# A kernel of four layers on one core: GpSimd's attention products in eight instructions instead of four, and new orders of all engines

## The chip, the cores and the metric

The kernel runs on one core of a Trainium2 chip. The metric is the device time of one execution in microseconds (us); the median of three runs of the kernel before is 1289.68 us, and the runs lie between 1289.52 and 1290.12. The engines have short names here: PE (TensorE; PEld its weight loads), DVE (VectorE), ACT (ScalarE), POOL (GpSimd) and SP (SyncE, which issues the DMAs).

## What is computed

The input x has 8 batches of 512 tokens with 128 numbers each. Four layers follow each other, and each result is `x = layernorm(x + layer(x))`:

```python
x = _layernorm(x + _L0_attn_ref(x, ...))   # A: gated delta rule over time, then a gated MLP
x = _layernorm(x + _L0_ffn_ref(x, ...))    # B: attention among 16 heads of one token, then 8 experts
x = _layernorm(x + _L1_attn_ref(x, ...))   # C: gated linear attention over time
x = _layernorm(x + _L1_ffn_ref(x, ...))    # D: softmax attention over 512 tokens, 8 heads
```

The change touches the attention of layer B, in which the 16 heads (16 x 8 numbers) of a single token look at each other:

```python
att = jnp.einsum('bthd,btgd->bthg', q, k) / np.sqrt(HD)   # 16 x 16 per token
att = jax.nn.softmax(att, axis=-1)
out = jnp.einsum('bthg,btgd->bthd', att, v).reshape(b, t, D)
```

## The kernel before

A batch of 512 tokens is four tiles of 128 tokens, which lie on the 128 partitions. Each layer is a stream (A, B, C, D) with buffers and PSUM banks of its own (psA to psD), and each stream takes the 8 batches one after the other. The streams work at the same time on different batches: while D works on batch b, C works on b + 1, and A and B on b + 2 or so. Semaphores tie the steps of all engines together.

What an engine does, and in which order, is written out by hand as a string for each engine (PE_ORDER, ACT_ORDER, DVE_ORDER, POOL_ORDER, SP_ORDER). Each letter lets the stream of that name make its next step on that engine; S stands for steps of the setup. On SP, L is a load of x, K the spill and reload of a batch's q and k (stack), and O a store. A step ends at a `yield` in the stream's function. An engine works through its string strictly in this order: a step that waits for a semaphore holds up all letters behind it. The strings of the engines give a batch 37 letters of A, 17 of B, 17 of C and 78 of D on PE.

The steps on PE that matter here, counted from 0 in each batch:

- A: 8 to 19 build a triangular inverse in six levels; 20 to 30 are the eleven chunk steps (resid, delta and state, chunk after chunk, each waiting for DVE or ACT); 31 is outT, 32 the product with Wo, 33 a turn (transposes of four tiles), 34 to 36 the gated MLP.
- B: 0 a turn, 1 to 4 the q, k, v of the four tiles, 5 the turn of attn_tok (which needs the attention of all tiles), 6 the product with Wo, 7 a turn, 8 the router with the first of eight expert steps, 9 to 15 the others, 16 empty.
- C: 0 to 4 turn and projections, 5 to 12 the eight decay levels, 13 to 15 the state and output, 16 the product with Wo. After each level's product DVE multiplies by the decay (L1185, L1187, L1189) and copies under a mask (g_attnT, L999). After step 16 follow two norms (y3, then xn and x5) on DVE, POOL and ACT.
- D: 0 the turn of xn, 1 the projections of q, k and v, 2 to 33 the 32 score products whose row maxima DVE takes (L1237), 34 to 41 the maxima, 42 to 73 the scores again with the exponential on ACT, 74 to 77 the output. D's step 0 of the next batch waits for the end of this one (ln_mv[5]) and for xn of C.

Between D's steps 1 and 2 lies a round trip: ACT and POOL split q and k into three bf16 parts (L658, L663), SP writes them to memory (L465) and reads them back in another layout as q_stack and k_stack with twelve DMAs (L469), for which step 2 waits.

In stream B, for each tile j, POOL multiplies each head of q with each head of k (`queries_with_keys`, L603), DVE sums over d (L1085), takes the maximum and subtracts it (L1087, L1089), ACT takes the exponential, POOL multiplies by v (`probabilities_with_values`, L613), and DVE sums (L1101) and divides (L1104). A product has 2048 elements for each partition and is given as four instructions of 512 on two buffers (prod); only the last of them tells its semaphore. POOL does tiles 0 and 1, first q with k and then probabilities with v, and then tiles 2 and 3.

Of the kernel before, what the change touches and what calls it, by code (L numbers as in the profile page):

```python
# [25 lines left out]
NH1, HD1 = 16, 8  # L26
# [18 lines left out]
POOL_CHAINED = {"a": 5, "b": 5, "c": 8, "d": 4}  # L45

PE_ORDER = (
    "SAAAAASAAAAAAAAAAAAAAAAAAAAAAAAAAAAAAAAABABBABABAAAAAAAAAAAAAAAABABAAAAAAABAABABABABBBBBABAACCACCCCC"
    "ABCABBABABCCAACAAAAAACAACAAAAACACBABACAACABAABABAAAABABBDBBDABBAACCADDDCCDDDCDDDCDDDDADDBDABDDDADBAD"
    "DDBCDDDDDADDADDACDDDAABDADDDCDDDCADDADDDCADDADDDDDCADDDADDCADDADDCDDCDDADCADDCADDDABDABADAADABABABAD"  # L50
    "AADABBBBBBABAACDDDCADDDCCDDDCDDDDDDDDADDBDADDDBADDDACBDDBDDDDAACADDDBAADDDCDDADDDDADDACDDDDDADDACDDA"
    "DDADDCDDADCADDDDCADDDADDADDACDABCADBACADACBABAABABABABBBDBBDAACCACACCCDDDDDDDDDDABCADDDBADDDABBDCDDD"
    "BDDDDDDDDDDDADAADDDDDDDDAADDCADDDDADCADDDDADDADDCADDADDCADDADDCADDDADDDADDCDACADACADACBDABDAAAAABABB"
    "DBBDABBABBABADDDCDDCDDDDDDCDDDCDDDADCDDADDDCDDADDBDABBDDDADAACDDDADDDCDDBBDDCDDADDACDDDDADDCADDADDDA"
    "DDDDADDADDADDCADDADDCDADACDACAACADCADABBAAAAAABBDBDABABBABBABBDDDDDDDDDDDDADDADDDADDDCADDCDDCDDBDCDB"
    "DDADADCACDDDBDDBCBDADCDADDADDCADDADDDCADDADDDDCADDADDCADDADDCADDDADDDDACDADCADADACABCADBDAAAAABABBDB"
    "BDABBABBABADDDCDDCDDDDCDDCDDDBDCDDBDCDDBCDDDCDDDCDDBCDDDDCDDDBDDCDDDDDDDDCDDDDDDCDDCDDDDDCDDDCDDDDDD"
    "DDDDDDDDDBDBDBBBBBBBDDDBBDDBDDDDDDDDCDDCDDDCDDDCDDDCDDDDDDDDCDDDDCDDDDCDDDDCDDDCDDDCDDDCDDDDDCDDDCDD"
    "CDDDCDDDCDDDDDDDDDDDDDDDDDDDDDDDDDDDDDDDDDDDDDDDDDDDDDDDDDDDDDDDDDDDDDDDDDDDDDDDDDDDDDDDDDDDDD"
)  # L60
ACT_ORDER = (
    "ASAAAAAAAAAAAAAAAAAAAAAAAAAAAABABABAAAAAABAABAAABABAABABABABBAAAAAABACCCCAABABABAAAAABAAABAAABABAACB"
    "ABCBABCABAACADADDADDABACCCCAABABABAAAAAAAADDDADDDDDBDDADDBDDDADDDDDDDADDDDDADDBDDCDDBDDADCDDDDDABCAD"
    "BBBACDADBADDDADAAABACCCCAABABABAAAAAAAADDDADDDDDBDDBDDADDDDDDDADDDDADDDBDDDADBDDDDADDDDDDDACBDABCBBA"
    "DBCAAACDADDABADDCCACCAABABABAAAAAAAADDDDDDDBDADDDDBDDADDDDDADDDDADDBDDADDBDDADDDDDDDDCADDCABDBACBAAB"
    "DABCDADDADDAABCAACBCACBAAAABAAAAADDDDDDDDDDDDADDDDBDDADDBDDADDDDDDDADDDDADDBDDADDDBDCACADBACBADABABC"
    "DABDDADDAAAAAAAABABCACBCBACAAADDDDDDDDADDBDDADDBDDDADDDDDDADDDDADDBDDADDDBDDDDCADDDACBDABCBAABDABCDA"
    "DDADDAABCACBCBCBDDDDDDDDDDBDDDDDDBDDDCDDDDDDDCDDDDDDDDDDDBDDDCDBDCBDDBDDBDDBBBCCCCDDDDDDDDDDDDDDDDDD"
    "DDDDDDDDDDDCDDDDDCDDDDDDDCDCDDDDDDDDDDDDDDDDDDDDDDDDDDDDDDDDDDDDDDDDDDDDDDDDD"
)  # L70
DVE_ORDER = (
    "AASASSAAAAAAAAAAAAAAAAAAABBAABBBABABBABABABABABBBABAABAAAAAABBBBBABBBBBBAACACCCCBBAABBCBACBABBABABCA"
    "BCABABBBACBACABAACAABCABABBBABBBBDBBAACADDDDDDCDDDDDDDCDDDBDDDADADDDDDADDDDDDDCDACBABBBCABCABBBCABCA"
    "BCBACBBBABACDABACADABAABBBDABBBBBBBAADDDCADDDDDDDDDDDDDDDDDCDDDBAADDDDDDDDADCDBCBABBABABBCBACBACBACB"
    "CABBBACABDACABADACBABABBCBABBBBBBDAACACDDDDDDDCDDDCDDDBAADDDDBDDDDDDDDDDADDDDDBDBBACABACBBBABCABCABC"
    "ABBBACABACADACABDAACABBBBBBDBBABBABADDDDDDDDDDDDDDDDDDDDCCDDDDDAAADDDDDDDCDABCABCBBCBACBABBBABCABCAB"
    "CABBABACADBACADABACABBBDBBABBABBABDDDDDDDDDDDBDDDDDDDADDADDDDDACDDDDDDDCDBACBBCBABCABCABBBCABCABCABC"
    "ABABBACABDACABDAACABBBBBBDBBABBABADDDDDDDCDDDDDDDDCDDCDDDCDDDCDDBCDDDDDDDCDBCBBBCBCBBBCBCBBCDBBBBDBD"
    "BBBBBBBBDDBBDDDBDDDDDDDDDDDDDCDDDDDDDDDDDDDDCDCCCCCCCCCCDCDDDDDDDDDDDDDDDDDDDDDDDDDDDDDDDDDDDDD"
)  # L80
POOL_ORDER = (
    "ASASAAAAABBBABBBBBBBBBABCAAABBBABBBBBBBBBCCADDDDBDCAAABBBABBBBBBBCBBCDDDDADDBCAAABBBABBBBBBBBBDCCABD"
    "DCDDDAAABBBBABBBBBBCBBDCADDDDDBACAABBABBBBBBBBCDBBCADDDDDAAABCBBABBBBBBBBCBBDCADDDDDBACBBBBBBBBCBBCD"
    "BBDDDDDBCCCDDDDDDD"
)
SP_ORDER = (
    "LLLKOLKOLKOLKOLKOKOKOKO"
)

INPUTS = [  # L90
# [55 lines left out]
def build(nc, x_dram, w, out_dram, parts_dram):  # L146
    with ExitStack() as ctx:
# [271 lines left out]
        def prod_qk(j):  # L419
            return prod[:, j % 2, :].rearrange("p (h g d) -> p h g d", g=NH1, d=HD1)  # L420

        def prod_pv(j):
            return prod[:, j % 2, :].rearrange("p (h d g) -> p h d g", d=HD1, g=NH1)
# [64 lines left out]
        def _(pool):  # L488
# [95 lines left out]
            def stream_b(b):  # L584
# [9 lines left out]
                def queries_with_keys(j):  # L594

                    pool.wait_ge(qkv_done.sem, qkv_done.at(b, j + 1))
                    if j >= 2:
                        pool.wait_ge(pv_used.sem, pv_used.at(b, j - 1))
                    q = qkv[:, j, 0, :].rearrange("p (h o d) -> p h o d", o=1, d=HD1).broadcast_to([P, NH1, NH1, HD1])
                    k = qkv[:, j, 1, :].rearrange("p (o g d) -> p o g d", o=1, d=HD1).broadcast_to([P, NH1, NH1, HD1])  # L600
                    for h in range(0, NH1, NH1 // 4):
                        some = slice(h, h + NH1 // 4)
                        last = gp.tensor_tensor(prod_qk(j)[:, some], q[:, some], k[:, some], ALU.mult)  # L603
                    last.then_inc(qk_done.sem, 1)

                def probabilities_with_values(j):

                    pool.wait_ge(prob_done.sem, prob_done.at(b, j + 1))
                    v = qkv[:, j, 2, :].rearrange("p (o d g) -> p o d g", o=1, d=HD1).broadcast_to([P, NH1, HD1, NH1])
                    p = score[:, j].rearrange("p h (o g) -> p h o g", o=1).broadcast_to([P, NH1, HD1, NH1])  # L610
                    for h in range(0, NH1, NH1 // 4):
                        some = slice(h, h + NH1 // 4)
                        last = gp.tensor_tensor(prod_pv(j)[:, some], p[:, some], v[:, some], ALU.mult)  # L613
                    last.then_inc(pv_done.sem, 1)

                for t in range(0, NT, 2):
                    for step in (queries_with_keys, probabilities_with_values):
                        for j in (t, t + 1):
                            step(j)
                            yield  # L620
# [983 lines left out]
```

## Time and profile before

| | before |
|---|---|
| median of three runs | 1289.68 us |
| the profiled execution, its own time | 1292.91 us |
| span of the profiled execution | 1291.2 us |
| PE busy | 949.1 us (74%) |
| DVE busy | 846.9 us (66%) |
| POOL busy | 601.5 us (47%) |
| ACT busy | 531.5 us (41%) |
| granted clock of PE, mean | 0.857 of full speed |

The page gives the busy time of each engine, the chain of work that ended last, and the costliest groups of instructions. With four interleaved streams the busy shares are averages; waits and the timeline tell what holds an engine at a place. The timeline merges alike instructions: "x24" in a row are 24 instructions, and the idle time and its releaser stand in brackets.

### The profile page before, as it was taken

The page shows a single profiled execution, that of the slowest core. Times are in us where ns is not written, and L with a number is a line of the kernel's source. Part 1 is how long each engine was busy: PE and PEld are TensorE (multiplying, and loading weights), DVE is VectorE, ACT ScalarE, POOL GpSimd, SP SyncE. Part 2 cuts the span into 40 slices and gives each one's busy share as a digit, 9 for nine tenths or more (in the row PEclk, how much of TensorE's full clock was granted, in tenths as well). Part 3 has the DMA queues.
Part 4 walks back from the last instruction along what each step waited for, and adds up shares of the span by engine and source line. Part 5 has one row for each costly group of instructions (what it writes and reads, how often), then busy time and mean ns, then how long its engine had stood idle before and what let it go on. Part 6 is the DMA issues. An engine that isn't in the chain of part 4 may idle for free.

```text
span 1291.2 us, 15594 instructions
## 1 busy us (share of the span) xinstructions
PE 949.1 (74%) x5256; PEld 640.9 (50%) x5289; DVE 846.9 (66%) x1831; ACT 531.5 (41%) x1386; POOL 601.5 (47%) x669
## 2 busy tenths in 40 slices
PE   0774667678678968797788788878887676778285
PEld 0552455566355736574466556664665343444221
DVE  0211676885699558984797579958996797474060
ACT  1203224215445533456245555445445245135225
POOL 9002764764456533836464528643755267211200
PEclk9786699898899788998789989987999887679558
DMA  4000000001300130004000400040003100400500
GB/s 91 1 1 8 1 1 9 1 1 37 46 1 1 39 51 1 1 9 79 3 1 1 85 6 1 2 81 10 1 2 66 16 1 9 73 1 1 82 0 9
DMA packets 32320, 26.75 MB, mean 21 GB/s; under 512 B 5040, under 2 KB 30192, under 8 KB 32240
## 3 DMA queue, kind: packets, MB, share of 16 engines
q1 hardware_dynamic: 32240, 25.75, 11.3%
q8 instruction: 42, 0.69, 0.2%
q14 instruction: 38, 0.31, 0.1%
HBM read 17.35 MB, written 8.39 MB: 20 GB/s over the span
## 4 chain that ended last, share of the span: by engine, by line
PE 39%; DVE 26%; ACT 9%; DMA 8%; issue 7%; POOL 6%; SPq 4%; DVEq 0%; another core or an unknown queue 0%; ACTq 0%; POOLq 0%
PE psA L1277 14%; PE psD L1277 12%; PE psC L1277 7%; DVE neg_max L1237 6%; DMA k_stack<-parts 5%; PE psB L1277 3%; SPq L469 3%; DVE attn_tok L1101 2%; DVE score L1085 2%; DVE decay L1189 2%; DVE space_c L1187 2%; POOL prod L603 2%; DVE space_a L999 2%; DMA parts<-qk_part 2%; ACT space_d L688 1%
## 5 line engine op out<-in xcount | busy, mean ns | idle before, releaser
L603 POOL TENSOR_TENSOR prod<-qkv 128x512 f32<-128x512 f32 x128 | 169.9, 1360 | 98.7 <-DVE qkv L1078 85.7
L1237 DVE TENSOR_REDUCE neg_max<-psD 128x1 f32<-128x512 f32 x256 | 157.4, 683 | 82.9 <-PE psD L1277 82.8
L613 POOL TENSOR_TENSOR prod<-score,qkv 128x512 f32<-128x512 f32 x128 | 162.1, 1304 | 69.7 <-ACT score L688 69.6
L1277 PE MATMUL psD<-k_stack,q_stack 96*128 96x512 bf16 x256 | 105.6, 469 | 89.7 <-DMA k_stack<-parts 75.2
L688 ACT ACTIVATE space_d<-psD 128x512 f32<-128x512 f32 x256 | 142.3, 596 | 69.3 <-PE psD L1277 59.0
L550 POOL TENSOR_TENSOR var_eps<-mv,eps_ln 128x4 f32<-128x4 f32 x32 | 6.5, 202 | 272.9 <-DVE mv L988 272.9
L1277 PE MATMUL psC<-space_c 128*128 128x128 f32 x608 | 94.1, 297 | 43.3 <-DVE g_attnT L999 37.4
L1277 PEld LDWEIGHTS psC<-space_c 128*128 128x128 f32 x608 | 83.6, 206 | 57.7 <-DVE decay L1189 43.1
L1277 PE MATMUL psA<-space_a 128*128 128x128 f32 x576 | 88.5, 309 | 27.8 <-DVE space_a L999 24.5
L1277 PEld LDWEIGHTS psD<-k_stack,q_stack 96*128 96x128 bf16 x256 | 26.3, 107 | 161.1 <-DMA k_stack<-parts 77.4
L1277 PEld LDWEIGHTS psA<-space_a 128*128 128x128 f32 x576 | 81.1, 219 | 34.6 <-DVE space_a L999 15.0
L1277 PE MATMUL psD<-q_stack,k_stack 128*128 128x512 bf16 x223 | 76.8, 387 | 20.7 <-ACT space_d L688 14.2
L1277 PE MATMUL psB<-experts,hTB 128*128 128x256 f32 x256 | 78.2, 446 | 2.8 <-DVE acc L1151 1.7
L1151 DVE SCALAR_TENSOR_TENSOR acc<-psB,mix,acc 128x128 f32<-128x128 f32 x256 | 70.2, 344 | 14.6 <-PE psB L1277 13.5
L1085 DVE TENSOR_REDUCE score<-prod 128x256 f32<-128x2048 f32 x32 | 72.7, 2273 | 2.6 <-POOL prod L603 2.6
L688 ACT ACTIVATE q_stack<-psD 32x512 bf16<-32x512 f32 x64 | 33.4, 582 | 99.4 <-PE psD L1277 99.3
L1101 DVE TENSOR_REDUCE attn_tok<-prod 128x128 f32<-128x2048 f32 x32 | 72.2, 2256 | 0.5 <-POOL prod L613 0.5
L1277 PE MATMUL psD<-space_d,v_aug 128*32 128x512 f32 x512 | 66.7, 603 | 1.2 <-issue 0.3
L688 ACT ACTIVATE join_p<-psA 128x256 f32<-128x256 f32 x48 | 18.6, 388 | 115.6 <-PE psA L1277 115.3
L1277 PEld LDWEIGHTS psD<-q_stack,k_stack 128*128 128x128 bf16 x256 | 23.2, 99 | 82.2 <-ACT space_d L688 76.2
L1277 PEld LDWEIGHTS psB<-experts,hTB 128*128 128x128 f32 x256 | 52.7, 223 | 18.9 <-DVE acc L1151 9.8
L688 ACT ACTIVATE space_a<-psA 128x512 f32<-128x512 f32 x56 | 33.4, 600 | 68.7 <-PE psA L1277 62.6
(267 smaller groups left out, 2120.2 us busy)
## 6 DMA issues: line engine op xcount, KB each, us to landing
parts<-qk_part SPq DMA_DIRECT2D x16, 384.0 KB, 2.4
q_stack<-parts SPq DMA_DIRECT2D x48, 128.0 KB, 4.5
k_stack<-parts SPq DMA_DIRECT2D x48, 128.0 KB, 7.8
x_in<-in_L_attn_x SPq DMA_DIRECT2D x8, 256.0 KB, 2.8
out<-y SPq DMA_DIRECT2D x8, 256.0 KB, 2.3
experts<-in_L_ffn_We SPq DMA_DIRECT2D x1, 512.0 KB, 8.5
w_L_attn_Wq<-in_L_attn_Wq SPq DMA_DIRECT2D x2, 64.0 KB, 2.2
w_L_attn_Wk<-in_L_attn_Wk SPq DMA_DIRECT2D x2, 64.0 KB, 2.1
```

The source lines that it names most:

```text
L469: sp.dma_start(to[n * HD2:(n + 1) * HD2, :, :], parts_dram[i, :, part, :].rearrange("(h d) t -> d h t", d=HD2)).then_inc(stacked.sem, 16)
L603: last = gp.tensor_tensor(prod_qk(j)[:, some], q[:, some], k[:, some], ALU.mult)
L613: last = gp.tensor_tensor(prod_pv(j)[:, some], p[:, some], v[:, some], ALU.mult)
L688: return nc.scalar.activation(out, in_, func, **more)
L999: return ve.copy_predicated(half_columns(out, l, h), mask, half_columns(source, l, h))
L1085: ve.tensor_reduce(score[:, j], prod_qk(j), AX.X, ALU.add).then_inc(dve_b.sem, dve_b.inc())
L1101: ve.tensor_reduce(attn_tok[:, j], prod_pv(j), AX.X, ALU.add).then_inc(pv_used.sem, 1)
L1151: ve.scalar_tensor_tensor(out=acc[:, j, :], in0=psB[:, n % 2, (2 * i + e) * D:(2 * i + e + 1) * D], scalar=mix[:, j, first + e:first + e + ...
L1187: ve.tensor_tensor(pairs(flat_k, m)[:, :, 0, :], pairs(flat_k, m)[:, :, 0, :], blocks[:, :, 1, :].broadcast_to([P, many, m]), ALU.mult)
L1189: ve.tensor_tensor(decay[n][:, :], blocks[:, :, 0, 0], blocks[:, :, 1, 0], ALU.mult).then_inc(decayed.sem, 1)
L1237: ve.tensor_reduce(neg_max[:, j, h:h + 1], bank(psD, n % 3), AX.X, ALU.max, negate=True).then_inc(max_done.sem, 1)
L1277: return pe.matmul(out, lhsT, rhs, start=start, stop=stop)
```

## The change

Both products of POOL go over 16 / 8 = 2 heads at a time instead of 4, so a product is eight instructions of 256 elements. All five order strings are replaced; each keeps its number of letters of every stream. Two of the strings are shown in part: PE_ORDER's third to seventh line, and SP_ORDER.

```diff
 PE_ORDER = (
...
-    "DDBCDDDDDADDADDACDDDAABDADDDCDDDCADDADDDCADDADDDDDCADDDADDCADDADDCDDCDDADCADDCADDDABDABADAADABABABAD"
-    "AADABBBBBBABAACDDDCADDDCCDDDCDDDDDDDDADDBDADDDBADDDACBDDBDDDDAACADDDBAADDDCDDADDDDADDACDDDDDADDACDDA"
-    "DDADDCDDADCADDDDCADDDADDADDACDABCADBACADACBABAABABABABBBDBBDAACCACACCCDDDDDDDDDDABCADDDBADDDABBDCDDD"
-    "BDDDDDDDDDDDADAADDDDDDDDAADDCADDDDADCADDDDADDADDCADDADDCADDADDCADDDADDDADDCDACADACADACBDABDAAAAABABB"
-    "DBBDABBABBABADDDCDDCDDDDDDCDDDCDDDADCDDADDDCDDADDBDABBDDDADAACDDDADDDCDDBBDDCDDADDACDDDDADDCADDADDDA"
...
+    "DDDCDDDCDDDACDABCBAACDDBDDDACDDDCDDDADCDDACDDDADDADDDADDDDDADDDADDDDDDDADDADDADADADABDABADAAABAABABA"
+    "ABAABABBBBBAADDDACDDACDDCDDCDDDCDDCDDACACDACADDCADDCDDDCDDBDDBDDDDACABBDDDACBDDDADDCADDCDDACDDADDDDA"
+    "DDDDADDDADDDDDADDDDDDADADDADDADADADABADABAADAAAABABABBBBABABBABADDDCDDCDDCDDDDCDDACDDCDACDABCADDCDAD"
+    "CBDDCDDDABCDDDDDDABCDDDACBDDDCDDADDADDCDDACADDDDADDDDADDDDDADDDADDDDDDDADDADDADADADBDAAABADAAABAABAA"
+    "BABBBBBABABADCDDCACDDCDDCDDCDDDCDADDACDDDCBDDACDDDDADBCDADDDDDDBBACABDDCDDDADDDADDDCDDADDCDDDCDDACDD"
...
 SP_ORDER = (
-    "LLLKOLKOLKOLKOLKOKOKOKO"
+    "LLKLOKLOKLOKLOKLOKOKOKO"
 )
...
@@ -598,8 +598,8 @@
                         pool.wait_ge(pv_used.sem, pv_used.at(b, j - 1))
                     q = qkv[:, j, 0, :].rearrange("p (h o d) -> p h o d", o=1, d=HD1).broadcast_to([P, NH1, NH1, HD1])
                     k = qkv[:, j, 1, :].rearrange("p (o g d) -> p o g d", o=1, d=HD1).broadcast_to([P, NH1, NH1, HD1])
-                    for h in range(0, NH1, NH1 // 4):
-                        some = slice(h, h + NH1 // 4)
+                    for h in range(0, NH1, NH1 // 8):
+                        some = slice(h, h + NH1 // 8)
                         last = gp.tensor_tensor(prod_qk(j)[:, some], q[:, some], k[:, some], ALU.mult)
                     last.then_inc(qk_done.sem, 1)
 
@@ -608,8 +608,8 @@
                     pool.wait_ge(prob_done.sem, prob_done.at(b, j + 1))
                     v = qkv[:, j, 2, :].rearrange("p (o d g) -> p o d g", o=1, d=HD1).broadcast_to([P, NH1, HD1, NH1])
                     p = score[:, j].rearrange("p h (o g) -> p h o g", o=1).broadcast_to([P, NH1, HD1, NH1])
-                    for h in range(0, NH1, NH1 // 4):
-                        some = slice(h, h + NH1 // 4)
+                    for h in range(0, NH1, NH1 // 8):
+                        some = slice(h, h + NH1 // 8)
                         last = gp.tensor_tensor(prod_pv(j)[:, some], p[:, some], v[:, some], ALU.mult)
                     last.then_inc(pv_done.sem, 1)
 
```

As an example of how the strings are read, this is PE_ORDER between D's steps 1 and 2 of batch 1, decoded (letter, and its step in its batch):

```
before: A32 B10 B11 B12 B13 B14 B15 A33 B16 A34 A35 C0
after:  A22 A23 A24 B7 A25 A26 B8 A27 B9 A28 A29 B10 A30 A31 B11 A32 B12 B13 B14 B15 B16 A33 A34
```

## Rows read from the trace of the kernel before

**Rows 1.** Page, parts 1 and 4: busy time; the chain by line

```profile
PE 949.1 (74%) x5256; PEld 640.9 (50%) x5289; DVE 846.9 (66%) x1831; ACT 531.5 (41%) x1386; POOL 601.5 (47%) x669
...
PE psA L1277 14%; PE psD L1277 12%; PE psC L1277 7%; DVE neg_max L1237 6%; DMA k_stack<-parts 5%; PE psB L1277 3%; SPq L469 3%; DVE attn_tok L1101 2%; DVE score L1085 2%; DVE decay L1189 2%; DVE space_c L1187 2%; POOL prod L603 2%; DVE space_a L999 2%; DMA parts<-qk_part 2%; ACT space_d L688 1%
```

**Rows 2.** Windows: stretch, length, busy (x) of PE, PEld, DVE, ACT, POOL; clock

```profile
745.00:875.00 130.00, 108.66 (x655) 77.18 (x660) 102.81 (x217) 67.52 (x183) 69.97 (x74) 0.91 0.12 23
875.00:1006.00 131.00, 107.66 (x655) 74.16 (x660) 107.88 (x233) 63.60 (x164) 73.59 (x79) 0.92 0.12 21
```

**Rows 3.** Waits: who waited for whom, us in total, times, longest us

```profile
PE psD L1277 <- DMA k_stack<-parts: 75.2, 8, 20.5
...
PE psC L1277 <- DVE g_attnT L999: 37.4, 25, 3.0
```

**Rows 4.** Timeline of PE, the first and the seventh batch of stream D

```profile
307.77 0.60 PE L1282 MATMUL psD<-ident,xn 128*128 128x128 f32 x4
...
1084.36 2.37 PE L1277 MATMUL psD<-owT,xnT 128*128 128x128 f32 x8 [0.69 <-ACT xnT L688]
1088.73 1.11 PE L1282 MATMUL psB<-ident,attn_tok 128*128 128x128 f32 x4 [2.00 <-DVE attn_tok L1104]
1090.77 1.09 PE L1282 MATMUL psD<-ident,xn 128*128 128x128 f32 x4 [0.92 <-DVE mv L988]
```

**Rows 5.** Timeline of PE, from the second batch of stream D to the next

```profile
424.93 1.39 PE L1277 MATMUL psD<-owT,xnT 128*128 128x128 f32 x8
...
437.15 0.89 PE L1282 MATMUL psD<-ident,xn 128*128 128x128 f32 x4
...
442.53 1.54 PE L1277 MATMUL psD<-vwT,xnT 128*128 128x128 f32 x8
...
445.39 7.87 PE L1277 MATMUL psB<-experts,hTB 128*128 128x256 f32 x24
453.10 0.60 PE L1282 MATMUL psA<-ident,xsA 128*128 128x128 f32 x4
...
467.49 1.46 PE L1277 MATMUL psD<-k_stack,q_stack 96*128 96x512 bf16 x3 [7.35 <-DMA k_stack<-parts]
```

**Rows 6.** Timeline of PE, eleven steps of stream A alone, first and last

```profile
83.64 0.46 PE L1277 MATMUL psA<-ident,space_a 128*128 128x128 f32 x2 [0.74 <-DVE space_a L999]
...
94.67 0.80 PE L1277 MATMUL psA<-resid,space_a 128*128 128x128 f32 x2 [0.44 <-DVE resid L1045]
```

**Rows 7.** Timeline of DVE, the same steps without and with products on POOL

```profile
229.08 0.42 DVE L1187 TENSOR_TENSOR space_c<-space_c,decay 128x256 f32<-128x256 f32 x1
229.41 0.28 DVE L1189 TENSOR_TENSOR decay<-decay 128x128 f32<-128x128 f32 x1
...
243.09 1.48 DVE L1187 TENSOR_TENSOR space_c<-space_c,decay 128x256 f32<-128x256 f32 x1
244.49 1.24 DVE L1189 TENSOR_TENSOR decay<-decay 128x32 f32<-128x32 f32 x1
```

**Rows 8.** Timeline of POOL, the products beside them, and two short instructions

```profile
217.99 0.20 POOL L550 TENSOR_TENSOR var_eps<-mv,eps_ln 128x4 f32<-128x4 f32 x1 [4.05 <-DVE mv L988]
218.15 0.20 POOL L552 TENSOR_TENSOR neg_mean<-mv,minus_one 128x4 f32<-128x4 f32 x1
...
244.39 4.96 POOL L613 TENSOR_TENSOR prod<-score,qkv 128x512 f32<-128x512 f32 x4
```

**Rows 9.** Groups by form: busy us, mean ns, idle before; two DVE lines

```profile
L1187 DVE TENSOR_TENSOR space_c<-space_c,decay 128x256 f32<-128x256 f32 x56 | 45.7, 817 | 0.0
L1185 DVE TENSOR_TENSOR space_c<-space_c,decay 128x256 f32<-128x256 f32 x56 | 38.0, 678 | 19.3 <-PE psC L1277 19.3
```

**Rows 10.** Line L1187: duration min/median/max in ns

```profile
L1187 DVE TENSOR_TENSOR space_c<-space_c,decay x56: 400/420/1510, 225.0 to 1172.9; 128x256 f32<-128x256 f32 x56
```

**Rows 11.** Groups by line and form, the first product on POOL

```profile
L603 POOL TENSOR_TENSOR prod<-qkv 128x512 f32<-128x512 f32 x128 | 169.9, 1360 | 98.7 <-DVE qkv L1078 85.7 <-DVE attn_tok L1101 13.0
```

**Rows 12.** Tile prod: duration min/median/max in ns, of the second product

```profile
L613 POOL TENSOR_TENSOR prod<-score,qkv x128: 1249/1276/1698, 148.4 to 1083.4; 128x512 f32<-128x512 f32 x128
```

## What the change will do: the prediction

> **What bounds the kernel now.** I began with the page. PE is busy for 949 of 1291 us and no other engine for more, but the chain that ended last changes its engine every few microseconds: no line holds more than 14% of it, and the DMA of k_stack stands in it with 5%, the two decay lines of DVE (L1187, L1189) with 2% each [rows 1]. So four streams that hold each other up are to be read by the period of one batch, not by one engine. The period is read from the timeline of PE. Stream D opens each batch with the turn of xn. The first of them starts at 307.8, the seventh at 1090.8, which makes 783.0 / 6 = 130.5 us a batch [rows 4]. Within such a period the windows give PE 108 busy, DVE 103 to 108 and POOL 70 to 74 [rows 2]. Some 23 us of PE's time are thus idle, and the question is which waits make them.
>
> The list of waits answers: the largest on PE is the landing of k_stack, 75.2 us in eight times, 20.5 of them in one; the other seven are 54.7 / 7 = 7.8 us each. The second is the mask copy of stream C (g_attnT), 37.4 us [rows 3]. The timeline shows where the first lies. In D's second batch the projections for q, k and v end at 442.53 + 1.54 = 444.1, and the first score product, which needs the reloaded stacks, starts at 467.5 after 7.35 us idle [rows 5]. The round trip through ACT, POOL and two DMAs is 23.4 us and PE has work for 16 of it.
>
> **The new orders.** They are read by counting: a batch has 37 letters of A, 17 of B, 17 of C and 78 of D on PE, so the place of a letter in its batch is its count modulo that. Three things differ in the same way in every middle batch.
> First, between D's step 1 (projections) and step 2 (first score) PE_ORDER had 8, 12, 10, 9, 11, 9, 7 letters of other streams in batches 0 to 6; it now has 17, 23, 20, 21, 22, 21, 11. Batch 7 has none in either.
> Second, C's last step (its product with Wo, which opens the way to the next xn) stood behind D's steps 71, 77, 75, 76, 75 and 62 of the batch before; it now stands behind 47, 45, 47, 53, 45 and 50.
> Third, between D's last step and the first of its next batch there were 7, 16, 9, 11, 9, 1 letters; now there are 2, 3, 1, 2, 3, 0.
> So D used to stop while C ended, and PE then had little left for the round trip. Now D goes on at once, and the steps that stood in the pause (the chunk steps 20 to 30 of A, the experts of B) stand in the round trip.
>
> **Price of the fuller round trip.** The 23 letters of the second batch are nine chunk steps, outT, Wo, two turns, a gate with its up, and all eight expert steps with the router. Eleven chunk steps alone took 94.67 + 0.80 - 83.64 = 11.8 us with waits [rows 6]; PE's own part of one is 0.46 to 0.80, so nine are 4.1 to 9.7. Six expert steps took 7.87, eight take 10.5 [rows 5]. The rest are seven products or turns of 0.6 to 1.5 us, 9 us together as an estimate from rows 5. The sum is 23.6 with the waits covered, 29.2 with none, against 23.4 that have to be filled. So PE no longer waits for the DMA in batches 0 to 5; of the 7.8 us, 0 to 5.6 come back as waits of chunk steps that nothing covers. I take 2.8, the middle: 5.0 a batch, 30 us in six.
> **The same from D's side.** D's last product of the second batch ends at 424.93 + 1.39 = 426.3 and its next turn is at 437.15: a pause of 10.8 us [rows 5]. Where one letter stood in it, it was 1090.77 - (1084.36 + 2.37) = 4.0 us, and its end was DVE's own last statistics of D [rows 4]. So 6.8 us come free in each of the five pauses that were long, 34 us; the first score comes 0.2 to 5.8 us late, 3.0 in the middle, in six batches, 18. That leaves 16. PE is the busier side, so I take 26, nearer to its 30. What is late next is D's first score by its own order, no more by the DMA. In batch 6 the three more letters are two expert steps and an empty one, 3 us of its wait.
>
> **Price of the split: DVE.** Two inputs in SBUF make the difference. L1187 takes 0.42 us and L1189 0.28 where POOL has no product; with products on POOL they take 1.48 and 1.24, the second beside the product at 244.39 [rows 7, 8]. L1187 ranges from 400 to 1510 ns with a mean of 817 [rows 9, 10]. A stall is thus at most 1510 - 420 = 1.09 us, a little less than the distance of two product instructions, (4.96 - 1.25) / 3 = 1.24 us [rows 8, 12]: DVE waits for one instruction, not for the four of a product. For an instruction of 256 elements a straight line through 4 elements (0.16 us from start to start, [rows 8]) and 512 (1.24) gives 0.16 + 252 x 1.08 / 508 = 0.70 us; a stall is then 1.09 - 0.54 = 0.55, half. How much of it lies on the chain: each of the two lines has 2% of it, 26 us to the rounding of the page. Of L1187's, (817 - 400) / 817 is stall, 13 us; of L1189's at most 56 x 0.28 = 16 is work, so 10 are stall [rows 1, 7, 9, 10]. Half of 23 is 11.5. As C's end no longer gates D, I keep three quarters, 9 us. L1185 waits too ((678 - 400) x 56 = 15.6 us, half is 8) but is not among the chain's large lines: bounds 0 and 8 us, taken at 0.
> **Price of the split: POOL.** A product becomes 8 x 0.70 = 5.6 us instead of 4.96, and the 64 products some 39 us more. Bounds: 0, if the fixed part overlaps; 52, if an instruction pays its whole 0.20 us duration of rows 8 as a fixed part. POOL is busy 70 to 74 us of 130 [rows 2], so most of it fits; L603 has 2% of the chain [rows 1], 26 us, and an eighth of this is 3. With the second product's smaller part I take 4.
>
> The GPSIMD Engine Reference of the Trainium skill (Performance versus the Vector engine) speaks against the change: every instruction pays its dispatch by software, and one tensor_tensor of 2048 elements is given as 4497 ns. An estimate by that page and rows 8, (4 x 1.24 - 4.50) / 3 = 0.15 us for each further instruction, gives 4.50 + 7 x 0.15 = 5.6 us for eight, as the straight line does; where the change loses by it is rival four. No run shows one product in one instruction.
>
> **Sum.** Against the profiled execution's own 1292.9 us (span 1291.2 and 1.7 around it): - 26 - 3 - 9 + 4 = - 34, so 1258.9. The median of the runs, 1289.7, lies 3.2 below that execution; the prediction for a median is 1255.7, said as 1256. SP_ORDER now has each load of x (L) behind the stack (K) of a batch and no longer ahead of it, and ahead of the store (O). A load waits for xx1 of A, which now stands inside D's round trip, so in the old place it would hold up the spill; the load itself is wanted only when A starts over, after the round trip. I cost it at nothing; with that cover gone it costs one load's landing a batch. The orders of ACT, DVE and POOL make the same moves and are priced with PE's; on POOL the products of a batch still stand ahead of D's steps.
>
> **Rivals.**
> Rival one, faster still: the fill covers its own waits and the locked ops shorten every stream. Then the round trip gives 6 x 7.8 = 47, the split 9 + 8 = 17, batch 6 gives 3, POOL costs 4: 63 less, 1227. For it: 23 us of idle PE a period leave room. Against: chunk steps wait for each other and have little beside them.
> Rival two, the wait only moves: the chunk steps run with all their waits (5.6 of the 7.8), and C's levels, now packed beside D's scores on a DVE that is busy 103 to 108 of 130 [rows 2], take the other 2.2. Only the split is left, 9 - 4 = 5: 1285.
> Rival three, the split does nothing, as DVE waits for the whole run of products. Then 9 is lost: 1265. The 1.09 us against 4.96 speak against it.
> Rival four, slower: POOL becomes the wait of PE in stream B. Between B's first qkv (step 1) and the turn of attn_tok (step 5) PE_ORDER had 85 to 99 letters in batches 3 to 5 and now has 75 to 82, on average 12 fewer; at 130.5 / 149 us a letter this is 10 us less cover, and POOL needs 8 x 0.61 = 5 us more. Before, that turn is seen waiting once, 2.0 us at 1088.73 [rows 4]; how much slack the others had no row shows. The wait starts where the slack was under 15 us, and at 5.7 us a batch (34 / 6) the gain is gone; with a slack of 7 it is 8 us a batch, and 1256 + 48 = 1304. PE would hold the next turn of xn behind it. For it: the products wait for DVE's qkv before they start [rows 11], so they can't start earlier. Against: POOL is busy for little over half a period.
>
> **How the numbers follow.** Forecast 0.50 (1235 to 1275, by 0 to 5.6 us of chunk waits in six batches, +-17, and the bounds of L1185), rival one 0.12, rival two 0.16 (0.04 of it within 0.2% of 1289.7), rival three 0.04, rival four 0.18. About 0.2% is what a measurement of this kernel can tell from no change. Faster 0.50 + 0.12 + 0.12 + 0.04 = 0.78, same 0.04, slower 0.18. The range goes from 1218 to 1294; it leaves out the far part of rival one (0.04) and most of rival four (0.16).
>
> **What would show it.** The period from turn to turn of xn at about 125 us instead of 130.5; the wait of PE for k_stack near 25 us in all, nearly all of it in the last two batches; the longest L1187 near 1.0 us instead of 1.51; products at 0.70 us an instruction. A wait of PE for attn_tok of over 5 us a batch would be rival four; an unchanged maximum of L1187, rival three; chunk steps of A as PE's largest wait, rival two.

## Result, and the profile after

The changed kernel takes 1254.94 us (median of four runs, 1251.56 to 1261.63), a ratio of 0.9751 to the kernel before, with an interval of 0.9715 to 0.9787. That is 1 us from the 1256 forecast. The experiments will show that this came about by two errors of some 20 us with opposite signs. The profiled execution was the slowest of the four: 1261.63 us, with a span of 1259.9.

The page of the changed kernel, busy time and the chain by engine and by line, against [rows 1]:

```profile
PE 965.9 (77%) x5261; PEld 650.4 (52%) x5289; DVE 803.5 (64%) x1831; ACT 532.0 (42%) x1386; POOL 639.4 (51%) x925
...
PE 37%; POOL 26%; DVE 19%; ACT 9%; issue 5%; SPq 2%; DMA 2%; another core or an unknown queue 0%; DVEq 0%; ACTq 0%; POOLq 0%
PE psA L1277 14%; POOL prod L613 13%; PE psD L1277 9%; POOL prod L603 9%; PE psB L1277 6%; DVE neg_max L1237 6%; PE psC L1277 6%; DVE acc L1151 2%; ACT space_d L688 1%; DVE space_c L1187 1%; ACT xsA L688 1%; SPq L477 1%; ACT q_stack L688 1%; POOL ln_rstd L555 1%; DVE bn L983 1%
```

Of the eight landings of k_stack in the chain before, one is left, that of the last batch, and the decay lines of DVE have nearly gone from it. In their place stand POOL's products with 13% and 9%; before, L603 held 2%. POOL is busy 38 us longer.

The waits (who waited for whom, us in total, times, longest), against [rows 3]:

```profile
PE psC L1277 <- DVE g_attnT L999: 25.0, 30, 3.2
...
DVE score L1085 <- POOL prod L603: 21.2, 17, 3.0
...
PE psD L1277 <- DMA k_stack<-parts: 20.0, 1, 20.0
...
DVE attn_tok L1101 <- POOL prod L613: 8.8, 9, 2.9
```

Of the eight waits for k_stack one is left, that of the last batch, 20.0 us. The other seven, 54.7 us before, are gone. New in size are DVE's waits for the products, together 30.0 us.

The windows of two middle batches, against [rows 2], and of D's projections in its second batch:

```profile
745.00:875.00 130.00, 110.53 (x670) 76.21 (x673) 103.92 (x240) 64.06 (x167) 75.47 (x108) 0.95 0.14 23
876.00:1003.00 127.00, 110.02 (x618) 75.69 (x621) 93.02 (x208) 60.52 (x149) 76.56 (x110) 0.88 0.12 22
421.90:429.80 7.90, 7.89 (x25) 5.87 (x25) 0.01 (x1) 5.24 (x18) 4.78 (x5) 0.50 0.10 33
```

The timeline of PE (start, duration, operation, idle time before it and its releaser), against [rows 4, 5]:

```profile
291.98 1.06 PE L1282 MATMUL psD<-ident,xn 128*128 128x128 f32 x4
...
413.36 1.29 PE L1277 MATMUL psD<-owT,xnT 128*128 128x128 f32 x8
...
417.69 0.66 PE L1282 MATMUL psD<-ident,xn 128*128 128x128 f32 x4 [1.38 <-ACT xn L688]
...
427.10 2.66 PE L1277 MATMUL psD<-vwT,xnT 128*128 128x128 f32 x8
...
455.42 0.81 PE L1277 MATMUL psD<-k_stack,q_stack 96*128 96x512 bf16 x3
...
1053.83 1.09 PE L1282 MATMUL psD<-ident,xn 128*128 128x128 f32 x4 [2.22 <-DVE mv L988]
```

From D's last product to its next turn it is 417.69 - (413.36 + 1.29) = 3.0 us, where it was 10.8. The first score starts without a wait. From the end of the projections to it there are 455.42 - (427.10 + 2.66) = 25.7 us, where there were 23.4. The projections themselves ran at a granted clock of 0.50, the lower of its two levels (1.2 GHz), and the last of them took 2.66 us, where it took 1.54. The period from turn to turn is (1053.83 - 291.98) / 6 = 127.0 us, where it was 130.5 and about 125 was forecast.

The groups by form (busy us, mean ns, idle before and its releaser) of two POOL lines and two DVE lines, against [rows 9, 11]:

```profile
L603 POOL TENSOR_TENSOR prod<-qkv 128x256 f32<-128x256 f32 x256 | 188.5, 772 | 64.8 <-DVE qkv L1078 64.8
L613 POOL TENSOR_TENSOR prod<-score,qkv 128x256 f32<-128x256 f32 x256 | 180.6, 744 | 15.3 <-ACT score L688 15.3
...
L1187 DVE TENSOR_TENSOR space_c<-space_c,decay 128x256 f32<-128x256 f32 x56 | 31.9, 570 | 0.0
L1185 DVE TENSOR_TENSOR space_c<-space_c,decay 128x256 f32<-128x256 f32 x56 | 25.6, 458 | 17.1 <-PE psC L1277 16.5
```

The same two DVE lines as minimum, median and maximum in ns, against [rows 10]:

```profile
L1187 DVE TENSOR_TENSOR space_c<-space_c,decay x56: 408/420/1506, 220.8 to 1137.1; 128x256 f32<-128x256 f32 x56
...
L1185 DVE TENSOR_TENSOR space_c<-space_c,decay x56: 398/426/967, 220.5 to 1136.7; 128x256 f32<-128x256 f32 x56
```

And the timeline of POOL where it does the products of two tiles, against [rows 8]:

```profile
254.48 11.37 POOL L603 TENSOR_TENSOR prod<-qkv 128x256 f32<-128x256 f32 x16
265.82 11.38 POOL L613 TENSOR_TENSOR prod<-score,qkv 128x256 f32<-128x256 f32 x16
```

Sixteen instructions take 11.37 us, so a product takes 5.69. And there is no gap: POOL goes through four products, 22.7 us, without once waiting for DVE or ACT.

### The profile page after: what moved, and what is told of

It reads as the page before. It is cut to its first block, busy times and chain, and to the rows that moved or that the text cites. A ratio compares the mean times of both kernels' runs of the same rounds, so it can differ in the third digit from the quotient of the medians.

```text
span 1259.9 us, 15855 instructions
## 1 busy us (share of the span) xinstructions
PE 965.9 (77%) x5261; PEld 650.4 (52%) x5289; DVE 803.5 (64%) x1831; ACT 532.0 (42%) x1386; POOL 639.4 (51%) x925
## 4 chain that ended last, share of the span: by engine, by line
PE 37%; POOL 26%; DVE 19%; ACT 9%; issue 5%; SPq 2%; DMA 2%; another core or an unknown queue 0%; DVEq 0%; ACTq 0%; POOLq 0%
PE psA L1277 14%; POOL prod L613 13%; PE psD L1277 9%; POOL prod L603 9%; PE psB L1277 6%; DVE neg_max L1237 6%; PE psC L1277 6%; DVE acc L1151 2%; ACT space_d L688 1%; DVE space_c L1187 1%; ACT xsA L688 1%; SPq L477 1%; ACT q_stack L688 1%; POOL ln_rstd L555 1%; DVE bn L983 1%
## 5 line engine op out<-in xcount | busy, mean ns | idle before, releaser
L603 POOL TENSOR_TENSOR prod<-qkv 128x256 f32<-128x256 f32 x256 | 188.5, 772 | 64.8 <-DVE qkv L1078 64.8
L613 POOL TENSOR_TENSOR prod<-score,qkv 128x256 f32<-128x256 f32 x256 | 180.6, 744 | 15.3 <-ACT score L688 15.3
L1277 PE MATMUL psD<-k_stack,q_stack 96*128 96x512 bf16 x256 | 98.1, 443 | 32.2 <-DMA k_stack<-parts 20.0
L1277 PE MATMUL psC<-space_c 128*128 128x128 f32 x608 | 90.9, 289 | 34.5 <-DVE g_attnT L999 25.0
L1277 PE MATMUL psA<-space_a 128*128 128x128 f32 x576 | 84.6, 298 | 31.3 <-DVE space_a L999 28.5
L1277 PEld LDWEIGHTS psC<-space_c 128*128 128x128 f32 x608 | 78.0, 196 | 58.4 <-DVE decay L1189 36.8
L1277 PEld LDWEIGHTS psA<-space_a 128*128 128x128 f32 x576 | 77.0, 207 | 41.8 <-DVE space_a L999 19.0
L579 POOL TENSOR_TENSOR xx<-x_in,x 128x512 f32<-128x512 f32 x8 | 10.1, 1268 | 115.8 <-DVE x L1058 115.8
```

What stands on the lines that cost most here:

```text
L1277: return pe.matmul(out, lhsT, rhs, start=start, stop=stop)
```

## Experiments

A table that serves all of them cuts the span of each profiled execution at D's first and seventh turn of xn (rows of PE's timeline, as 307.77 and 1090.77 in [rows 4]). "Six batches" is the time between the two. Each row is one execution, and executions of one kernel differ by some us: that of "after" took 6.7 us more than its kernel's median, that of e2 0.4 less.

| kernel | first turn | six batches | rest | span |
|---|---|---|---|---|
| before | 307.8 | 783.0 | 200.4 | 1291.2 |
| after | 292.0 | 761.8 | 206.1 | 1259.9 |
| e1: old orders, eight | 318.6 | 761.2 | 201.0 | 1280.8 |
| e2: new orders, four | 287.1 | 749.6 | 202.8 | 1239.4 |
| e4: after, early score | 295.3 | 820.5 | 204.6 | 1320.4 |
| e5: e2 and 27 us on POOL | 292.2 | 754.3 | 206.0 | 1252.5 |
| e7: before and 27 us on POOL | 308.0 | 769.8 | 201.9 | 1279.7 |
| e12: before, setup later | 294.6 | 779.6 | 201.5 | 1275.7 |

### Each part alone: e1 and e2

e1 is the kernel before with both products in eight:

```diff
-                    for h in range(0, NH1, NH1 // 4):
-                        some = slice(h, h + NH1 // 4)
+                    for h in range(0, NH1, NH1 // 8):
+                        some = slice(h, h + NH1 // 8)
```

> The split alone: the kernel before with eight instructions of 256 elements for each product, all old orders. My theory (the orders bring most of the gain, the split 9 - 4 = 5 us): 1289.6 - 5, so 1275 to 1290. Rival 'the split is what brings it, the orders only follow': 1255 to 1265. Rival 'POOL is in the way': slower than 1290, up to 1289.6 + 39. In each case the longest L1185 should fall from 1.5 to about 1.0 us and the products take 0.68 us from start to start.

e2 is the changed kernel with the same edit backwards, so the new orders alone:

```diff
-                    for h in range(0, NH1, NH1 // 8):
-                        some = slice(h, h + NH1 // 8)
+                    for h in range(0, NH1, NH1 // 4):
+                        some = slice(h, h + NH1 // 4)
```

> The orders alone: the changed kernel with four instructions of 512 elements for each product. My theory: the orders keep their gain, 1254.9 + 5 = 1260 (1255 to 1268). Rival 'the new orders need the split' (DVE stalls twice as long on their path): 1275 to 1290. Rival 'POOL bounds the new kernel': a product is 4.86 us instead of 5.41, so 8 x 0.55 = 4.4 us a batch less, 35 us in eight: about 1220 to 1240.

Measured: e1 1282.92 us, 0.9909 (0.9883 to 0.9935); e2 1241.55 us, 0.9600 (0.9580 to 0.9621). The kernel before took 1293.58 us on their chip. So the orders alone bring 52 us, and the split, added to them, takes 13 away again (1254.94 against 1241.55). These two ran on different chips; by the ratios to the kernel before, 0.9751 and 0.9600, it takes some 19. Added to the old orders the split brings 11. By the table this is the difference of two effects: the six batches of e1 are 21.8 us shorter than before, and D's first turn comes 10.8 us later. The chain of e2 has POOL at 6%, a quarter of what it has after:

```profile
PE 48%; DVE 27%; ACT 9%; issue 6%; POOL 6%; SPq 2%; DMA 2%; DVEq 0%; another core or an unknown queue 0%; ACTq 0%; POOLq 0%
```

The waits of e2:

```profile
PE psD L1277 <- DMA k_stack<-parts: 19.6, 1, 19.6
...
DVE score L1085 <- POOL prod L603: 4.3, 4, 1.4
...
DVE attn_tok L1101 <- POOL prod L613: 0.9, 2, 0.5
```

And its groups by form:

```profile
L1187 DVE TENSOR_TENSOR space_c<-space_c,decay 128x256 f32<-128x256 f32 x56 | 35.2, 628 | 0.0
L1185 DVE TENSOR_TENSOR space_c<-space_c,decay 128x256 f32<-128x256 f32 x56 | 27.1, 484 | 17.7 <-PE psC L1277 17.1
```

Two things are to be seen. With instructions as long as before, the new orders alone bring L1187 from 817 ns to 628 and L1185 from 678 to 484: they moved C's levels away from the products. When L1187 starts, POOL is in a product in 21 of 56 cases before and in 9 in e2 (counted in the timelines of DVE and POOL). With L1189, the busy time of the three decay lines (sums over the groups by form) is 124.0 us before, 84.6 in e2 and 76.0 after; in e1 it is 107.8. So the split saves DVE 16 us in the old orders and 9 in the new ones. And it costs DVE waits: for the two products together 5.2 us in e2 and 30.0 after, 25 more; in the old orders they grow from 3.1 to 13.5 in e1, by 10. In the old orders the saving is the larger of the two, in the new ones the loss is.

The minimum, median and maximum of L1187 in e1:

```profile
L1187 DVE TENSOR_TENSOR space_c<-space_c,decay x56: 407/939/954, 233.5 to 1162.5; 128x256 f32<-128x256 f32 x56
```

The longest has fallen from 1510 ns to 954, but the median has risen from 420 to 939: a stall is half as long and meets more of the instructions. Of the 56, 31 now start while a product runs, where it was 21. The mean fell from 817 only to 709 ns.

### Is it the round trip: e4

e4 is the changed kernel with D's first score put back, in batches 0 to 5, to where it stood before, 8 to 12 letters behind the projections. One of the lines:

```diff
-    "BABBBBBABABADCDDCACDDCDDCDDCDDDCDADDACDDDCBDDACDDDDADBCDADDDDDDBBACABDDCDDDADDDADDDCDDADDCDDDCDDACDD"
+    "DBABBBBBABABACDDCACDDCDDCDDCDDDCDADDACDDDCBDDACDDDDADBCDADDDDDDBBACABDDCDDDADDDADDDCDDADDCDDDCDDACDD"
```

> One step moved: the changed kernel, with D's step 2 (the first score product) in PE_ORDER of batches 0 to 5 as close behind step 1 as it was before (8, 12, 10, 9, 11, 9 letters instead of 17 to 23), all else as it is. My theory (PE's wait for the landing of k_stack is on the path): the wait comes back with 7 to 12 us in each of the six batches and the time rises by 30 to 60 us: 1285 to 1315. Rival 'the wait only moved, something else sets the period': the wait is seen in the list but the time stays within 5 us, 1250 to 1260.

Measured: 1314.3 us, 1.0168 (1.0131 to 1.0204), 59 more than after. The wait is back, in its place:

```profile
PE psD L1277 <- DMA k_stack<-parts: 75.5, 7, 18.8
```

and in the timeline of PE of e4:

```profile
460.76 0.61 PE L1277 MATMUL psD<-k_stack,q_stack 96*128 96x512 bf16 x1 [9.24 <-DMA k_stack<-parts]
```

55.5 us of wait more make 59 us of time by the medians (54 by the ratios), and the table has all of it between the first and the seventh turn. In these orders a wait of PE for the round trip is paid in full. Why the kernel is slower even than the one before was not tried; all else of its orders is new.

### The first letters: e12

The strings also begin differently: PE's "SAAAAASA" is now "AAAASASA". The setup step S that waits for the last weights stood ahead of A's first steps and now stands behind four of them. I had not read this ahead of the result. e12 is the kernel before with this alone:

```diff
-    "SAAAAASAAAAAAAAAAAAAAAAAAAAAAAAAAAAAAAAABABBABABAAAAAAAAAAAAAAAABABAAAAAAABAABABABABBBBBABAACCACCCCC"
+    "AAAASASAAAAAAAAAAAAAAAAAAAAAAAAAAAAAAAAABABBABABAAAAAAAAAAAAAAAABABAAAAAAABAABABABABBBBBABAACCACCCCC"
```

> One letter moved: the kernel before, with the first S of PE_ORDER (which waits 32.4 us for the last weights) behind four steps of A as in the change, and the second S behind one more A. Theory 'part of the change's gain is made at the start, and the prediction overlooked it': the first products of POOL start at 125.3 instead of 135.6, and the time falls by up to 10 us, 1280 to 1286. Rival 'a later wait takes it up' (the old orders wait for something else in the first batches): within 3 us of the kernel before.

Measured: 1281.56 us, 0.9933 (0.9909 to 0.9957), 9 us less than the 1290.95 of its chip. The start of PE's timeline in e12:

```profile
18.95 1.09 PE L1282 MATMUL psA<-ident,xsA 128*128 128x128 f32 x4 [18.95 <-ACT xsA L688]
...
32.03 0.42 PE L1295 MATMUL psC<-ident,w_L_ffn_Wdown 128*64 128x128 f32 x1 [2.46 <-DMA experts<-in_L_ffn_We]
```

The same start in the kernel before:

```profile
32.43 0.39 PE L1295 MATMUL psC<-ident,w_L_ffn_Wdown 128*64 128x128 f32 x1 [32.43 <-DMA experts<-in_L_ffn_We]
```

There the whole of PE waited 32.43 us for the weights. In e12 A is under way at 18.95, and D's first turn comes 13 us earlier.

### The length of the instructions in the new orders: e3, e6, e8

The changed kernel with both products in sixteen (e3), two (e6) and one (e8); in e3:

```diff
-                    for h in range(0, NH1, NH1 // 8):
-                        some = slice(h, h + NH1 // 8)
+                    for h in range(0, NH1, NH1 // 16):
+                        some = slice(h, h + NH1 // 16)
```

in e6:

```diff
-                    for h in range(0, NH1, NH1 // 8):
-                        some = slice(h, h + NH1 // 8)
+                    for h in range(0, NH1, NH1 // 2):
+                        some = slice(h, h + NH1 // 2)
```

and in e8:

```diff
-                    for h in range(0, NH1, NH1 // 8):
-                        some = slice(h, h + NH1 // 8)
+                    for h in range(0, NH1, NH1):
+                        some = slice(h, h + NH1)
```

> The same split once more: the changed kernel with sixteen instructions of 128 elements for each product. By a line through 0.676 us (256) and 1.214 (512) one takes 0.41, a product 6.5 instead of 5.4 us, 8.8 us a batch more on POOL; a DVE stall falls from 0.54 to 0.27. My theory of the prediction (POOL fits beside the rest): 1250 to 1262. Rival 'POOL bounds the new kernel' (the chain after has 22% of POOL's products): 7 to 8 batches x 8.8, so 1310 to 1325.

> The split undone further: the new orders with two instructions of 1024 elements for each product. By the line through 0.676 and 1.214 us one takes 2.29, a product 4.58 instead of 4.86, 2.2 us a batch less, 18 in eight. Theory 'POOL bounds the new orders': 1224 to 1238, less what the longer DVE stalls (up to 2.2 us) take. Rival 'the stalls of DVE weigh as much': 1242 to 1260.

> One instruction of 2048 elements for each product in the new orders. By the same line 4.44 us a product, 0.42 less than with four, 3.4 us a batch; a DVE operation with two inputs in SBUF that meets it may wait up to 4.3 us. Theory 'POOL bounds the new orders': 1215 to 1235. Rival 'the stalls of DVE weigh as much': 1250 to 1290.

| instructions a product | us | ratio, interval | POOL busy | longest L1185, ns |
|---|---|---|---|---|
| 1 (e8) | 1291.64 | 0.9989 (0.9960 to 1.0019) | 562.5 | 4722 |
| 2 (e6) | 1279.35 | 0.9871 (0.9813 to 0.9930) | 577.0 | 2568 |
| 4 (e2) | 1241.55 | 0.9600 (0.9580 to 0.9621) | 601.2 | 1509 |
| 8 (after) | 1254.94 | 0.9751 (0.9715 to 0.9787) | 639.4 | 967 |
| 16 (e3) | 1342.77 | 1.0380 (1.0322 to 1.0437) | 711.8 | 4306 |

With longer instructions DVE's stalls grow, with shorter ones POOL's time, and four stands at the bottom. Down to eight the longest stall falls with the instruction. With sixteen it does not. The timeline of POOL in e3:

```profile
269.79 10.80 POOL L603 TENSOR_TENSOR prod<-qkv 128x128 f32<-128x128 f32 x26
```

and of DVE:

```profile
276.83 4.04 DVE L1089 TENSOR_TENSOR score<-score,score_max 128x256 f32<-128x256 f32 x1
```

L1089 takes 0.42 us at its shortest; here it ends at 280.87, when POOL's run has just ended (280.59). It waited for what was left of the run, not for one instruction of 0.45 us. Its mean in e3 is 1916 ns, against 737 before.

### The price of POOL's time: e5 and e7

In e5 (new orders) and e7 (the kernel before) the products stay at four, and POOL clears an unused tile ahead of each product, 64 times 0.415 us from start to start, 26.6 us:

```diff
+        spare = sb("spare", [P, 430], BF16)
...
+                def spend():
+                    if spared.n:
+                        pool.wait_ge(spared.sem, spared.n)
+                    gp.memset(spare[:, :], 0.0).then_inc(spared.sem, spared.inc())
...
+                    spend()
                     for h in range(0, NH1, NH1 // 4):
```

> The price of POOL's time by itself, without the split: the new orders with four instructions of 512, and ahead of each product POOL fills a spare tile that nobody reads, about 0.45 us (the split's own cost is 0.55 us a product). Theory 'POOL bounds the new orders': 64 x 0.45 = 29 us more than the new orders with four (1241.6), so 1258 to 1272; the rest of the split (shorter DVE stalls) then gives back 1241.6 + 35 - 1254.9 = 22. Rival 'POOL fits beside the rest, the split loses at the hand-overs between POOL and DVE': 1241 to 1247.

> The same spare fill in the kernel before (old orders, four instructions). Theory 'POOL bounds only the new orders': up to 10 us over the kernel before; the gain of the split alone, 10.7 us, is then that of the shorter stalls with little taken from it. Rival 'POOL's time is on the path in either order': 25 to 35 us over the kernel before, and the shorter stalls give some 40.

The timeline of POOL in e5:

```profile
256.84 0.45 POOL L599 MEMSET spare<- 128x430 bf16 x1
257.25 4.94 POOL L611 TENSOR_TENSOR prod<-qkv 128x512 f32<-128x512 f32 x4
262.98 0.46 POOL L599 MEMSET spare<- 128x430 bf16 x1 [0.79 <-ACT score L697]
263.40 5.20 POOL L622 TENSOR_TENSOR prod<-score,qkv 128x512 f32<-128x512 f32 x4
```

Measured: e5 1251.68 us, 0.9656 (0.9609 to 0.9703), 10 us more than e2 by the medians and 7 by the ratios (4 against the ratio of e11, the repetition of e2 below). That is 0.15 to 0.38 us for each us of POOL. The split adds 639.4 - 601.2 = 38 us to POOL; at that price this is 6 to 14.5 us of its 13 to 19. In the table e5 and the changed kernel lose alike against e2 outside the six batches: 5 us ahead of them and 3 behind. So POOL's time costs without any split. It is a net price, since DVE stalls less in e5 too (L1187 has a mean of 512 ns there and 628 in e2).

e7: 1282.41 us, 0.9910 (0.9875 to 0.9945), 11 less than the 1293.18 of its chip. The total is what the split brought in e1, with instructions that are as long as before. PE's wait for the mask copy fell as in e1 (37.4 before, 24.9 in e1); the row of e7, where L1008 is L999 of before:

```profile
PE psC L1286 <- DVE g_attnT L1008: 24.6, 22, 3.4
```

and L1187 (L1196 in e7) went to nearly the mean of e1, 709 ns:

```profile
L1196 DVE TENSOR_TENSOR space_c<-space_c,decay 128x256 f32<-128x256 f32 x56 | 39.3, 702 | 0.0
```

So a gain of 11 us can be had in the old orders without shorter instructions. The two kernels do not come by it alike, though. In e7 the stalls are as long as before, and fewer instructions meet one: POOL is in a product at 15 of 56 starts of L1187, where it was 21 before and is 31 in e1. And by the table e7 gains 13 us in the six batches and nothing ahead of them, where e1 gains 22 and loses 11. What the shorter instructions are worth by themselves in the old orders is not shown.

### Which product: e9, e10, and e2 again as e11

e9 has the first product (q with k) in eight and the second (probabilities with v) in four; e10 the other way round; e11 is e2 on their chip. The edit of e9 (that of e10 is the same at the first product, and that of e11 is e2's):

```diff
                     p = score[:, j].rearrange("p h (o g) -> p h o g", o=1).broadcast_to([P, NH1, HD1, NH1])
-                    for h in range(0, NH1, NH1 // 8):
-                        some = slice(h, h + NH1 // 8)
+                    for h in range(0, NH1, NH1 // 4):
+                        some = slice(h, h + NH1 // 4)
```

> New orders, the first product (q with k, L603) in eight instructions, the second (probabilities with v, L613) in four. C's decay levels, where DVE still stalls, lie beside the first products; the second end the attention. Theory 'POOL's time costs 0.38 us for each us wherever it is spent': half of the split's 13 us, 1248 against 1241.6 (four, four) and 1254.9 (eight, eight). Rival 'only the second product is at the end of the chain, and the first profits from shorter stalls': 1236 to 1243, a version better than both kernels.

> New orders, the first product in four instructions, the second in eight. Theory 'POOL's time costs the same wherever': 1248. Rival 'only the second product is at the end of the chain': 1252 to 1258, the whole loss of the split.

> The new orders with four instructions once more, on the same chip as the two mixed versions, as their measure: 1241.6 and within 5 us of it by every theory.

Measured, with 1287.79 us before: e9 1239.29 us, 0.9621 (0.9567 to 0.9676); e10 1254.49 us, 0.9750 (0.9696 to 0.9804); e11 1240.52 us, 0.9626 (0.9579 to 0.9673). The split of the first product costs nothing, that of the second costs all, 14 us. DVE's waits in e10:

```profile
DVE score L1085 <- POOL prod L603: 7.1, 6, 2.4
...
DVE attn_tok L1101 <- POOL prod L613: 6.7, 7, 2.1
```

and in e9:

```profile
DVE score L1085 <- POOL prod L603: 14.2, 12, 3.0
...
DVE attn_tok L1101 <- POOL prod L613: 0.5, 1, 0.5
```

In e9 DVE waits more in all, 14.7 us against 13.8, and yet that kernel is faster. The difference is in what PE waits for. In e10:

```profile
PE psB L1282 <- DVE attn_tok L1104: 5.8, 3, 3.5
...
PE psD L1282 <- ACT xn L688: 5.7, 4, 2.0
```

The wait for attn_tok is 2.4 us in e11 and 1.7 in e9, that for xn, ahead of D's turn, 0.4 and 1.0. In the changed kernel they are 7.4 and 6.5 us, in e2 2.6 and 0.4. Where the second comes from is seen in the timelines of POOL, ACT and PE of e10:

```profile
902.81 11.23 POOL L613 TENSOR_TENSOR prod<-score,qkv 128x256 f32<-128x256 f32 x16
914.00 0.20 POOL L640 TENSOR_TENSOR var_eps<-mv,eps_ln 128x4 f32<-128x4 f32 x1
...
916.70 0.35 POOL L651 TENSOR_TENSOR ln_shift<-neg_mean,ln_rstd 128x4 f32<-128x4 f32 x2
...
917.08 1.65 ACT L688 ACTIVATE xn<-space_c,ln_shift,ln_rstd 128x128 f32<-128x128 f32 x4 [1.54 <-POOL ln_shift L651]
...
918.79 0.75 PE L1282 MATMUL psD<-ident,xn 128*128 128x128 f32 x4 [2.03 <-ACT xn L688]
```

C's last norm (L640 to L651) stands right behind two second products in POOL's string. It starts when they end, ACT makes xn with it, and D's turn on PE waits for xn. At this place in e11 the two products take 10.04 us, and the turn waits 0.37 us.

These waits are not the whole of the loss. The span of e10 is 12.1 us longer than that of e11. PE is idle for 5.8 us of this; for the other 6.3 its instructions, equal in number, are busy longer (963.0 us against 956.7), at a mean granted clock of 0.858 against 0.869. Whether the lower clock follows from the waits was not tried.

The best kernel seen is thus the new orders with the second product in four; whether the first is in four or eight can't be told apart (e9 and e11). It is some 3.8% faster than the kernel before, and some 1.2% faster than the changed one.

## Why the prediction was right or wrong

**The round trip: right in its mechanism, a little short.** PE's wait for k_stack was forecast at 25 us in the last two batches; it is 20.0, in the last alone. The pause was forecast at 4.0 us; it is 3.0. The work between the projections and the first score was forecast at 23.6 to 29.2 us; it is 25.7. That the projections would run at the lower level of the clock (2.66 us for one that took 1.54 [rows 5]) was not foreseen. Batch 6 got four more letters (11 against 7), not three, and its wait is gone, not 3 us shorter. The period was forecast at about 125 us; it is 124.9 in e2 and 127.0 with the split. Forecast for the round trip were 26 us in the six batches. e2, without the split, has 783.0 - 749.6 = 33 there. How much of them is the round trip and how much the 39 us by which C's decay lines became shorter was not separated; the forecast had given that second effect of the orders no term. e4 shows that the wait alone is worth its full length in the new orders.

**The start: not priced.** D's first turn comes 20.7 us earlier in e2. The prediction read the strings only between D's steps and counted the middle batches; the first letters were in the diff and were not read. e12 shows 13 of these 20.7 us in its profile and 9 us in its median. Where the rest comes from was not tried.

**The split on DVE: the stall right, the sum wrong.** The stall at its longest was forecast to fall from 1.09 to 0.55 us; the longest L1185 fell from 1.50 to 0.97, by 0.53. The step that failed is "Half of 23 is 11.5", with the three quarters kept of it. It takes as given that the same instructions meet a stall, and that the orders leave the stalls where they were. Neither holds: in e1 the stalled part of L1187 fell from 417 to 309 ns of mean, by a quarter, and in the new orders the split took its mean only from 628 to 570 ns, 3 us of busy time. L1185, taken at nothing, fell by 1 to 2 us of busy time in either order. The longest L1187 was forecast near 1.0 us and stayed at 1.51. The trace of the changed kernel shows why:

```profile
727.82 1.51 POOL L590 TENSOR_TENSOR x<-x,r_L_ffn_bo 128x512 f32<-128x512 f32 x1
728.11 1.51 DVE L1187 TENSOR_TENSOR space_c<-space_c,decay 128x256 f32<-128x256 f32 x1
```

POOL has instructions of 512 elements outside the products, which the change leaves as they are, and both L1187 of 1.5 us (this one and one of 1.50 at 854.33) stand beside such an instruction.

**The split on POOL: the size right, the price wrong.** An instruction at 0.70 us and 5.6 us a product were forecast; it is 0.71 and 5.69, and POOL is busy 38 us longer where 39 were forecast. The failed step is the price of 4 us, "an eighth of" the chain's 2%. A share of the chain does not price more work: POOL has 6% of it in e2 and 26% with eight instructions, for 38 us of its time. The runs give 6 to 14.5 us by the price of e5, and 14 by e10, all of it for the second product's 19 us on POOL; the first product's 19 cost nothing (e9).

This is in part rival four's mechanism, at some 14 us and not the 52 that it was given (4 and 48 more). DVE's sum waits for the second product, and PE's wait for attn_tok grew, to 5.8 us in e10 and 7.4 after, but in eight batches and not in each of them. The other part stands in no rival: C's last norm is behind the second products on POOL, and PE's wait for xn grew from 0.4 us to 5.7 in e10 and 6.5 after. The estimate of 5.6 us for eight instructions by the Trainium skill's GPSIMD Engine Reference (Performance versus the Vector engine) is borne out by the 5.69 us, and its 4497 ns for one instruction of 2048 elements by the mean of 4544 ns for L603 in e8. The conclusion drawn from it, that the finer cut loses, holds in the new orders from four instructions to eight. It does not hold there from one to four (1291.64 and 1241.55 us), nor in the old orders (e1).

**The sum.** Forecast were -29 for the orders and -5 for the split. By medians they are -52 (e2) or -47 (e11) and +13; by the ratios the split is +16 to +19. (The kernels ran on different chips, so the medians do not add up to the -35 measured.) The orders were worth 18 to 23 us more than forecast and the split 18 to 24 less. That the sum came within 1 us of the result is luck. SP_ORDER, costed at nothing, was not tried by itself.

**The rivals.** Rival one gave the round trip 47 us and the split 17; it falls, as the six batches of e2 gained 33, the shorter decay lines among them, and the split lost. Rival two, that the wait only moves, falls by the gain of e2 and e11. Rival three, that DVE waits for the whole run, falls at eight by L1185's 0.97 us, and is what happens at sixteen.

## What to carry to other kernels

A change of two parts is to be priced in sequence: what a second part gains has to be counted in the kernel that the first part leaves behind, where the stalls may have gone and another engine may be on the path. An engine's share of the chain does not price more work on it; to know that price, let the engine spend some known microseconds at the place in question and read what they cost: here 19 us cost 14 at one product and nothing at the other. What stands behind the work in the engine's own string pays too, as C's norm did. And the first letters of an order are as much a part of it as the middle ones.

## What was not expected of the hardware

DVE's operations with two inputs in SBUF waited for about one POOL instruction at 256, 512, 1024 and 2048 elements: the longest L1185 is 967, 1509, 2568 and 4722 ns, with products' means of 744 to 772, 1297 to 1349, 2374 to 2439 and 4533 to 4544 ns an instruction. At 128 elements, with instructions 0.415 us apart, DVE did not get in between them and waited for 4.04 us to the end of the run; the longest L1089 there is 5021 ns. The Trainium skill's SBUF — State Buffer (Who interferes with whom) tells of an exclusive lock between these two engines, and its "two separate sides" section of one held for the whole instruction. The runs at 256 elements and more agree with it; at 128 DVE waited longer than for one instruction, and why is open.
